# Cross attention in front of a mixture of experts: two heads at a time in the array's halves, constants in order of use, scores of a tile whole

**Profile.** One profiled execution on the slowest core, in us unless ns is written; L12 is line 12 of the kernel. 1 busy time (PEld: TensorE's weight loads), 2 busy tenths in 40 slices (PEclk: granted clock), 3 DMA queues, 4 the chain that ended last, 5 costly groups with the idle time before them and its releaser, 6 DMA issues.

```text
span 1930.8 us, 29263 instructions
## 1 busy us (share of the span) xinstructions
PE 1699.8 (88%) x10064; PEld 1016.3 (53%) x10064; DVE 1310.2 (68%) x2262; ACT 998.5 (52%) x1540; POOL 635.1 (33%) x596
## 2 busy tenths in 40 slices
PE   6888888858799899999999998989999998999857
PEld 1455555534246555555646465655555564645436
DVE  0577778756476767777686767677676867686624
ACT  3343343323456655665656565556656564655532
POOL 0244444541033323333323333233333232333224
PEclk9999999977799999999999999999999999999987
DMA  3244445564465655557555657555565556563330
GB/s 80 74 161 172 166 163 181 204 137 133 109 165 130 179 130 149 144 135 177 129 144 146 175 121 189 129 150 136 138 172 136 146 146 158 122 179 90 125 111 16
DMA packets 150696, 272.61 MB, mean 141 GB/s; under 512 B 26916, under 2 KB 65956, under 8 KB 148388
## 3 DMA queue, kind: packets, MB, share of 16 engines
q1 hardware_dynamic: 150564, 270.91, 52.3%
HBM read 164.41 MB, written 46.66 MB: 109 GB/s over the span
## 4 chain that ended last, share of the span: by engine, by line
PE 49%; DVE 16%; issue 12%; DMA 9%; POOL 6%; ACT 4%; SPq 3%; POOLq 0%; DVEq 0%; ACTq 0%
PE b_shared L1191 10%; PE b_shared L1207 10%; PE b_o L1153 7%; PE b_st L1138 7%; DVE neg_max L1499 6%; PE b_max L1118 5%; DMA z_turned<-o_raw 4%; DMA stack<-shift 2%; POOL w_parts L439 2%; PE b_shared L1166 2%; PE a_bank L229 2%; DMA z_scratch<-rz_turned 1%; PE b_shared L1095 1%; DVE r L1506 1%; DVE stats_b L1502 1%
## 5 line engine op out<-in xcount | busy, mean ns | idle before, releaser
L1499 DVE TENSOR_REDUCE neg_max<-b_max 128x2 f32<-128x1024 f32 x512 | 626.6, 1224 | 311.1 <-PE b_max L1118 306.4
L1333 ACT ACTIVATE prob_b<-b_st 128x1024 f32<-128x1024 f32 x512 | 526.1, 1027 | 468.3 <-PE b_st L1138 467.2
L1118 PE MATMUL b_max<-stack 48*128 48x512 f32 x1024 | 235.4, 455 | 60.8 <-DVE neg_max L1499 50.2
L1153 PE MATMUL b_o<-prob_b,v_aug 128*32 128x512 f32 x2048 | 280.0, 619 | 0.1
L1138 PE MATMUL b_st<-stack 49*128 49x512 f32 x1024 | 260.9, 505 | 19.2 <-ACT prob_b L1333 9.6
L1383 POOL TENSOR_TENSOR rstd_b<-var_eps_b,minus_half 128x1 f32<-128x1 f32 x128 | 91.1, 712 | 554.0 <-DVE var_eps_b L1505 554.0
L1376 POOL TENSOR_TENSOR hid_parts<-hid_full,hid_parts 128x512 fp32r<-128x512 f32 x128 | 168.9, 1320 | 184.3 <-ACT hid_full L1320 184.3
L1138 PEld LDWEIGHTS b_st<-stack 49*128 49x128 f32 x1024 | 98.4, 187 | 235.6 <-ACT prob_b L1333 109.2
L1207 PE MATMUL b_shared<-w,hid_parts 128*128 128x256 f32 x1536 | 205.0, 289 | 0.2 <-ACT hid_full L1320 0.2
L1207 PEld LDWEIGHTS b_shared<-w,hid_parts 128*128 128x128 f32 x1536 | 193.4, 196 | 14.9 <-issue 14.5
L1118 PEld LDWEIGHTS b_max<-stack 48*128 48x128 f32 x1024 | 99.9, 191 | 122.2 <-DVE neg_max L1499 96.9
(11 more groups left out here) (122 smaller groups left out, 2124.5 us busy)
## 6 DMA issues: line engine op xcount, KB each, us to landing
w_a<-w_scratch SPq DMA_DIRECT2D x32, 1024.0 KB, 5.8
stack<-qk_parts SPq DMA_DIRECT2D x256, 128.0 KB, 4.6
w<-w_scratch SPq DMA_DIRECT2D x64, 512.0 KB, 5.3
w_scratch<-w_parts SPq DMA_DIRECT2D x48, 512.0 KB, 3.8
stack<-qk_parts SPq DMA_DIRECT2D x256, 64.0 KB, 4.2
w_b<-w_scratch SPq DMA_DIRECT2D x16, 1024.0 KB, 6.4
w_full<-in_w_all SPq DMA_DIRECT2D x48, 256.0 KB, 3.8
rows<-in_rows SPq DMA_DIRECT2D x16, 768.0 KB, 5.3
```

What stands on the lines that cost most here:

```text
L1118: last = pe.matmul(max_banks[:, k, :], q_stack[stack_rows(h, 0), h // 2, qc * P:(qc + 1) * P], k_stack[stack_rows(h, 0), h // 2, :], start ...
L1153: last = pe.matmul(o_bank[32 * j:32 * j + 32, :], v_aug[:, odd, kc, first:first + VW], prob[:, (s - 1 + j // 2) % RING, j % 2, :], start=( ...
L1333: act.activation(prob[:, s % RING, :, :].rearrange("p n q -> p (n q)"), st_banks[:].rearrange("p n q -> p (n q)"), ACT.Exp).then_inc(prob_ ...
L1499: dve.tensor_reduce(neg_max[:, g, qc, half:HG:2], max_banks[:], X, ALU.max, negate=True).then_inc(max_done, 1)
```

**Timings so far.**

- measured time, median of 3 runs: 1928.78 us (1925.92 to 1934.01)
- the profiled execution's own time: 1932.53 us
- its span: 1930.8 us
- TensorE busy: 1699.8 us (88%)
- VectorE busy: 1310.2 us (68%)
- ScalarE busy: 998.5 us (52%)
- GpSimd busy: 635.1 us (33%)
- mean granted TensorE clock: 0.953

**Reference program.**

```python
def xattn(Q, K, V, W_q, W_k, W_v, W_o):      # 16 heads of 64; ONE k and v head shared by all
    q = (Q @ W_q).reshape(B, Sq, 16, 64).transpose(0, 2, 1, 3)
    k, v = K @ W_k, V @ W_v                  # [8, 64, 64]
    scores = einsum('bhqd,bkd->bhqk', q, k) / sqrt(64)
    scores = where(tril(ones(Sq, Sk)), scores, -1e9)
    attn = softmax(scores)
    out = einsum('bhqk,bkd->bhqd', attn, v).transpose(0, 2, 1, 3).reshape(B, Sq, 1024)
    return out @ W_o
# x: [8, 512, 256], ctx_1024: [8, 64, 256]
x = x + xattn(layernorm(x), ctx_1024, ctx_1024, ...)
x = x + ffn(layernorm(x), ...)               # gate picks 2 of 4 experts by sample; each an encoder layer
```

**Change tried.**

- W_q^T and W_o are stored with the odd heads on partitions 64 to 127 and the even heads on 0 to 63; W_k and W_v are given twice side by side, so that k^T and v^T come out on both halves. The matmuls for G then read rows 0 to 63 for one head and rows 64 to 127 for the next, into two banks of a score buffer; a pair is copied in one instruction, by ScalarE and VectorE in turn. v times W_o takes its odd heads from the upper half.
- The loads are issued in the order ctxT, Wk, Wv, WqT, first tile of x, identity, second tile, Wo, the others, and have three semaphores in place of one.
- TensorE computes both halves of a tile's scores and then turns the attention of the tile before; before, the transposes stood between the halves. The turned attention is copied in two halves with a semaphore count each, and the product with VW begins on the first.
- A buffer of 16 KB per partition is declared and not used, which leaves the layout behind it as before.

```diff
--- before.py
+++ after.py
@@ -80,14 +80,15 @@
 
         ident, colsum, minus_half, colsum_done = (keep[n] for n in ("ident", "colsum", "minus_half", "colsum_done"))
         G = sb("G", [P, C, H, B, SC])
-        WqT = sb("WqT", [DK, H, D])
-        Wo = sb("Wo", [DK, H, D])
+        WqT = sb("WqT", [P, H // 2, D])
+        Wo = sb("Wo", [P, H // 2, D])
+        sb("to_the_end_of_the_stacks", [P, 2, H // 2, D])
         ctxT = sb("ctxT", [P, C, B * SC])
-        kT = sb("kT", [DK, B * SC])
-        Wk = sb("Wk", [P, C, DK])
-        Wv = sb("Wv", [P, C, DK])
-        vT = sb("vT", [DK, B, SC])
-        vT_b = sb("vT_b", [DK, SC])
+        kT = sb("kT", [P, B * SC])
+        Wk = sb("Wk", [P, C, 2 * DK])
+        Wv = sb("Wv", [P, C, 2 * DK])
+        vT = sb("vT", [P, B, SC])
+        vT_b = sb("vT_b", [P, SC])
         VW = sb("VW", [P, M, D])
         xt = sb("xt", [P, T, D])
         xn = sb("xn", [P, 2, D])
@@ -111,10 +112,10 @@
         total = sb("total", [P, H])
         rz = sb("rz", [P, 2, H])
 
-        consts_in = sem("a_consts_in")
+        kv_in, wq_in, rest_in = sem("a_kv_in"), sem("a_wq_in"), sem("a_rest_in")
         x_in = [sem(f"a_x_in{t}") for t in range(T)]
         kv_mm, kv_sb = sem("a_kv_mm"), sem("a_kv_sb")
-        g_mm, g_sb = sem("a_g_mm"), sem("a_g_sb")
+        g_mm, g_sb = sem("a_g_mm"), [sem("a_g_by_act"), sem("a_g_by_dve")]
         vTb_ready = sem("a_vTb_ready")
         vw_mm, vw_sb = sem("a_vw_mm"), sem("a_vw_sb")
         xn_ready, xnT_mm, xnT_sb = sem("a_xn_ready"), sem("a_xnT_mm"), sem("a_xnT_sb")
@@ -151,15 +152,21 @@
         def sync(sp, gates, experts):
             for t in range(T):
                 sp.sem_inc(tile_stored[t], DMA)
-            for t in range(2):
+
+            def load_x(t):
                 sp.dma_start(xt[:, t, :], dram["x"][0, t * P:(t + 1) * P, :]).then_inc(x_in[t], DMA)
+
             for dst, src in ((ctxT, dram["ctxT"].rearrange("(c p) n -> p c n", p=P)),
                              (Wk, dram["Wk"].rearrange("(c p) n -> p c n", p=P)),
-                             (Wv, dram["Wv"].rearrange("(c p) n -> p c n", p=P)),
-                             (WqT, dram["WqT"]), (ident, dram["ident"]), (Wo, dram["Wo"])):
-                sp.dma_start(dst[:], src).then_inc(consts_in, DMA)
-            for t in range(2, T):
-                sp.dma_start(xt[:, t, :], dram["x"][0, t * P:(t + 1) * P, :]).then_inc(x_in[t], DMA)
+                             (Wv, dram["Wv"].rearrange("(c p) n -> p c n", p=P))):
+                sp.dma_start(dst[:], src).then_inc(kv_in, DMA)
+            sp.dma_start(WqT[:], dram["WqT"]).then_inc(wq_in, DMA)
+            load_x(0)
+            sp.dma_start(ident[:], dram["ident"]).then_inc(rest_in, DMA)
+            load_x(1)
+            sp.dma_start(Wo[:], dram["Wo"]).then_inc(rest_in, DMA)
+            load_x(2)
+            load_x(3)
 
             def store_tile(bm, t, n, prefetch):
                 rows = slice(t * P, (t + 1) * P)
@@ -215,20 +222,25 @@
 
         def tensor(pe, gates, experts):
 
-            pe.wait_ge(consts_in, 6 * DMA)
+            pe.wait_ge(kv_in, 3 * DMA)
             for n, w in enumerate((Wk, Wv)):
                 for c in range(C):
-                    last = pe.matmul(bank[n][0:DK, :], w[:, c, :], ctxT[:, c, :], start=(c == 0), stop=(c == C - 1))
+                    last = pe.matmul(bank[n][:], w[:, c, :], ctxT[:, c, :], start=(c == 0), stop=(c == C - 1))
                 last.then_inc(kv_mm, 1)
+            pe.wait_ge(kv_sb, 1)
+            pe.wait_ge(wq_in, DMA)
+
+            for n in range(C * H // 2):
+                c, j = divmod(n, H // 2)
+                if n >= 2:
+                    pe.wait_ge(g_sb[n % 2], n // 2)
+                for k in range(2):
+                    half = slice(DK * k, DK * k + DK)
+                    last = pe.matmul(score_banks[n % 2][:, 512 * k:512 * k + 512], WqT[half, j, c * P:(c + 1) * P],
+                                     kT[half, :], start=True, stop=True)
+                last.then_inc(g_mm, 1)
+            pe.wait_ge(rest_in, 2 * DMA)
             pe.wait_ge(kv_sb, 2)
-
-            for n in range(C * H):
-                c, h = divmod(n, H)
-                if n >= 2:
-                    pe.wait_ge(g_sb, n - 1)
-                pe.matmul(bank[n % 2][:], WqT[:, h, c * P:(c + 1) * P], kT[:], start=True,
-                          stop=True).then_inc(g_mm, 1)
-            pe.wait_ge(g_sb, C * H)
 
             def turn_xn(t, n):
                 pe.wait_ge(xn_ready, n + 1)
@@ -242,7 +254,7 @@
                 if half == 0:
                     pe.wait_ge(xnT_sb, n + 1)
                     if t == 1:
-                        pe.wait_ge(vw_sb, b * 4 + 4)
+                        pe.wait_ge(vw_sb, b * 4 + 2)
                     else:
                         if due(n - 1):
                             pe.wait_ge(shifted, n - 1)
@@ -257,19 +269,23 @@
                 pe.wait_ge(attn_ready, n + 1)
                 pe.wait_ge(attn_ready_dve, n + 1)
                 if due(n):
-                    pe.wait_ge(attnT_sb, n)
+                    pe.wait_ge(attnT_sb, n * 2)
+                if t == 0:
+                    pe.wait_ge(vw_sb, n + 4)
                 if isinstance(n, int) and n in (B * T - 3, B * T - 2):
                     experts.banks_free(n - B * T + 3)
-                for m in range(M):
-                    last = pe.transpose(attnT_bank[:, m, :], attn[:, t % 2, m * P:(m + 1) * P], ident[:])
-                last.then_inc(attnT_mm, 1)
+                for half in range(2):
+                    for m in range(4 * half, 4 * half + 4):
+                        last = pe.transpose(attnT_bank[:, m, :], attn[:, t % 2, m * P:(m + 1) * P], ident[:])
+                    last.then_inc(attnT_mm, 1)
 
             def attend(n):
-                pe.wait_ge(attnT_sb, n + 1)
                 if due(n):
                     pe.wait_ge(x1_ready, n)
-                for m in range(M):
-                    last = pe.matmul(out_bank[:, 0:D], attnT[:, m, :], VW[:, m, :], start=(m == 0), stop=(m == M - 1))
+                for half in range(2):
+                    pe.wait_ge(attnT_sb, n * 2 + (half + 1))
+                    for m in range(4 * half, 4 * half + 4):
+                        last = pe.matmul(out_bank[:, 0:D], attnT[:, m, :], VW[:, m, :], start=(m == 0), stop=(m == M - 1))
                 last.then_inc(out_mm, 1)
 
             def values(b):
@@ -277,7 +293,8 @@
                     for odd in range(2):
                         dst = score_banks[1][64 * odd:64 * odd + SC, 512 * k:512 * k + 512] if k < 2 else \
                             attnT_bank[64 * odd:64 * odd + SC, 4 * k - 8:4 * k - 4, :].rearrange("p m n -> p (m n)")
-                        last = pe.matmul(dst, vT_b[:], Wo[:, 4 * k + odd:4 * k + odd + 3:2, :], start=True, stop=True)
+                        half = slice(DK * odd, DK * odd + DK)
+                        last = pe.matmul(dst, vT_b[half, :], Wo[half, 2 * k:2 * k + 2, :], start=True, stop=True)
                     last.then_inc(vw_mm, 1)
 
             def turn_x2(t, n):
@@ -293,9 +310,9 @@
                 for t in range(T):
                     n = b * T + t
                     scores(b, t, n, 0)
+                    scores(b, t, n, 1)
                     if behind(first, t, 1):
                         turn_attn((t - 1) % T, n - 1)
-                    scores(b, t, n, 1)
                     if not (last and t == T - 1):
                         turn_xn((t + 1) % T, n + 1)
                     if t == 0:
@@ -312,6 +329,8 @@
                         gates.logits(0)
 
             turn_xn(0, 0)
+            for k in range(2):
+                pe.wait_ge(g_sb[k], C * H // 4)
             in_order(pe, steps)
             pe.wait_ge(shifted, B * T)
             for s in range(3):
@@ -337,14 +356,14 @@
 
         def scalar(act, experts):
             act.wait_ge(kv_mm, 1)
-            act.mul(kT[:], bank[0][0:DK, :], float(DK) ** -0.5).then_inc(kv_sb, 1)
+            act.mul(kT[:], bank[0][:], float(DK) ** -0.5).then_inc(kv_sb, 1)
             act.wait_ge(kv_mm, 2)
-            act.copy(vT[:].rearrange("p b s -> p (b s)"), bank[1][0:DK, :]).then_inc(kv_sb, 1)
-            act.wait_ge(kv_sb, 2)
-            for n in range(0, C * H):
-                c, h = divmod(n, H)
+            act.copy(vT[:].rearrange("p b s -> p (b s)"), bank[1][:]).then_inc(kv_sb, 1)
+            for n in range(0, C * H // 2, 2):
+                c, j = divmod(n, H // 2)
                 act.wait_ge(g_mm, n + 1)
-                act.copy(G[:, c, h, :, :].rearrange("p b s -> p (b s)"), bank[n % 2][:]).then_inc(g_sb, 1)
+                act.copy(G[:, c, 2 * j:2 * j + 2, :, :].rearrange("p h b s -> p (h b s)"),
+                         score_banks[0][:]).then_inc(g_sb[0], 1)
 
             def take_xnT(t, n):
                 act.wait_ge(xnT_mm, n + 1)
@@ -353,9 +372,10 @@
```

(20 more changed lines are left out.)

**Outcome.** The kernel now needs 1.4% less time.

The changed kernel took 1906.72 us (median of 4 runs, 1900.02 to 1907.17) against 1931.39 us (median of 4, 1925.92 to 1937.64): a ratio of 0.9858, 95% interval 0.9831 to 0.9885, or 24.7 us by the medians. The profiled execution took 1906.93 us, with a span of 1905.2 us. TensorE is busy 1690.2 us (1699.8 before), the mean granted clock is 0.949 (0.953).

A forecast was written before the change was run, and what follows sets the result against it. It took the opening as bound by the wait for constants and then TensorE in G, and most loop tiles by a GpSimd, VectorE, ScalarE circle. 1928.8 - 23 (opening) - 10 (loop) = 1896 us, range 1884 to 1910 us.

The forecast's parts named there:

- Constants in order of use, 12 us: Opening: waiting only for ctxT, Wk and Wv starts k and v near 6.5 us, G near 13 us; 12 us gained.
- Two heads at once, 11 us: G in the opening: two heads run together on two row halves, evictions set the pace; 18 us instead of 29.
- The loop, 10 us: Attention loop: whole scores help only each sample's fourth tile, about 1.2 us each over eight samples, 10 us.
- The sum carried to the end, 33 us: Whole kernel: 23 us from the opening and 10 from the loop come off 1928.8 us, experts unchanged, giving 1896 us.
- The forecast's slower outcome: Attention and G: later turned attention costs 1 us in each of 32 tiles, halves don't overlap; 1949 us, chance of slower 0.02.

**Why the prediction came true in the time, with two of its steps off.**

The main cause of the measured gain, 24.7 us (and 26.7 us on a second chip), is the opening: the first scores of the attention begin at 31.9 us instead of 56.0, 24.1 us earlier. The whole scores in the loop add 9.2 us. Together the attention ends 33.3 us earlier in the first traces of the two kernels (386.9 us against 420.2), and 31.7 to 33.5 us earlier over two traces of the changed kernel and three of the kernel before. About 5 us of it don't arrive at the end. These shares are read at landmarks in the traces; the times of the whole kernel are too scattered to tell edits of 2 to 12 us apart.

**Constants in order of use, 12 us: right, with the faster loads missed.** The prediction said that k and v would begin at 6.5 us instead of 18.16 because TensorE no longer waits for Wo, the last constant. They begin at 6.11 us. With W_q alone put back on 64 partitions they still begin at 6.02 us, so the new order with its shorter wait brings the 12 us without fast loads of W_q. What the prediction left out is that the loads became faster too. With all constants awaited again, and the rest of the change kept, k and v begin at 12.21 us and not at 18: the faster loads alone would have brought 6 of the 12 us, and the two gains overlap. W_q and W_o were held on 64 partitions and are now spread over 128. With W_q alone back on 64 partitions, the DMA rate from 6 to 10 us fell from 337 GB/s to 167. With all constants awaited as well it fell from 399 to 192, and k and v began at 14.95 us instead of 12.21, for 1 MB. By an estimate from this, two such arrays explain nearly all of the 6 us. The Trainium skill, page "SBUF — State Buffer", section "Door 1: The DMA port swizzle", says that partitions 0 to 63 reach only 8 of the 16 ports and gives 196 GB/s against 328 for 1 MiB. The trace agrees in direction, with a factor of 2.0 to 2.1 in place of 1.7.

**Two heads at once, 11 us: the mechanism was right, the pair's time was too small.** The forecast was a pair at 0.95 us, a turn of pair and VectorE copy at 2.28 us, and 18 us for G. The pair took 1.15 us from its start to its results and the turn 2.46 us. From G's start to the first scores it was 20.6 us, and 30.6 us in the kernel before. The halves do double the rate: in the trace the records of a half start 0.43 us apart whether the other half works or not, and two pairs without a wait took 2.00 us, against 3.46 us for the same eight records on one half. What the forecast had too small is the time until a pair's results are there, for which the copy has to wait. With both heads on the same rows, and pairs, buffers and copies kept, G took 29.1 us, 8.5 us longer, and the attention ended 9.8 us later. So of the 10.0 us gained from G's start to the first scores the halves bring 8.5, and all else that changed there, the larger copies on two engines with it, 1.5.

That the opening as a whole still came out at 24.1 us for a forecast of 23 is in part luck. The forecast left k and v at 6.5 us; they took 5.2 us in both traces of the changed kernel. But their matmuls took 5.4, 5.8 and 6.6 us in three traces of the kernel before and 5.3 to 6.7 us in the edits: the first records, 0.85 us apart, go at half the rate of the later ones, 0.43 us apart, and for how long differs from run to run, though the granted clock reads 1.00 throughout. Another 0.6 us come from v's copy, which no longer stands ahead of G. The Trainium skill, page "TensorEngine Tiling (Array Packing)", section "PSUM Bottleneck", says that tiling speeds up TensorE but not the copies out of PSUM (the memory that matmuls write to), and advises to use both ScalarE and VectorE for them. The trace agrees: TensorE was idle 2.6 us for VectorE's copies, 1.225 us each.

**The loop, 10 us: right, with a small loss that was not foreseen.** The prediction said that a circle of GpSimd, VectorE and ScalarE paces three of four tiles, and that only the fourth waits for the scores, with 1.2 us to gain there. The fourth went from 9.82 us to 8.50, or by as much, in seven of the eight samples (the last gained 0.2 us), 9.4 us in all, and the steady distances of the others stayed within 0.1 us, at 10.27 and 12.87 us. The loop's first distance, which was not in the forecast, became 2.1 us shorter. Against it, two second tiles took 1.5 and 0.7 us more, each behind a first tile in which the granted clock was 0.87 instead of 1.00, in both traces of the changed kernel. With the transposes put back between the halves of the scores the fourth tile took 9.87 us, and the attention ended 8.4 us later. With the turned attention copied whole it stayed at 8.5 us.

**The sum carried to the end, 33 us: the step that failed.** The prediction took the time of the experts' stretch as unchanged, since its code is. In the first traces it took 1518.3 us after the change and 1510.6 before, with 173.5 and 162.3 us of it at 1.2 GHz, the lower of the clock's two levels. A second trace of the unedited changed kernel had 142.4 us at 1.2 GHz and took 1507.7 us; two more of the kernel before had 145.5 and 172.4 us and took 1504.0 and 1517.2 us. So the same stretch varies by 13 us with the granted clock. At 0.33 us of time per us at 1.2 GHz, the 11 us more at 1.2 GHz in these two are 3.7 of the missing 7.7 us. At equal time at 1.2 GHz the kernels lie 27.8 us apart (standard error 1.4), which still leaves some 5 us of the 33 unexplained. They do not look like a draw: the first two of the 16 pairs of a sample and an expert, right behind the attention, took 174.8 and 174.7 us in the two traces of the changed kernel and 169.3, 170.4 and 172.3 us in the three of the kernel before, some 4 us more on average, while the other 14 pairs took 1332.0 and 1342.5 us against 1332.5 to 1343.9. That TensorE's denser order in the attention causes this is not shown: with the old order of the scores the stretch took 1516.9 us and its first two pairs 173.6 us. The cause of these 4 to 5 us stays open.

The forecast's slower outcome, an attention turned later that holds up every tile by 1 us while the halves of G don't overlap (1949 us), is out by both of its conditions: two tiles of 32 got longer by more than 0.2 us, by 2.2 us together, and the halves overlap.

**What to carry to other kernels.**

Before blaming a long wait for constants on their order, read the DMA rate while it lasts: with a weight spread over all 128 partitions the rate was twice that with the weight on 64, and the same layout lets two heads of 64 rows run in the array at once. Either a shorter wait or a faster load may do, and their gains need not add. Two row halves at once doubled the rate of the matmuls here, but a pair's results came only after 1.15 us, and the copies then set the pace, so cost such a turn as the time to the results plus the copy. Where a circle of other engines paces a loop, a new order on TensorE shortens only those tiles in which another engine really waits for it. A gain of 1 to 2% has to be read at landmarks in several traces, since the granted clock moves the rest of the kernel by more than half of a per cent from run to run, and an unchanged stretch behind the change should be split to see where a difference lies.

**What the runs showed of the hardware.**

- While 1 MB was loaded to 64 partitions, the DMA moved 167 and 192 GB/s from 6 to 10 us; with the same array spread over 128 partitions, 337 and 399 GB/s.
- Two fp32 matmuls of 64 rows and 512 columns had their results 1.15 us after their start on two row halves, at a granted clock of 1.00. Without a wait between them, four took 2.00 us on two halves and 3.46 us on one.
- The first matmul records of the kernel started 0.85 us apart and later ones of the same form 0.43 us apart, with a granted clock of 1.00 in both; this slower time made k and v last 5.2 to 6.7 us.
- 1,511 us of unchanged instructions took 1504.0 to 1521.3 us over the traces of this study, with 142 to 174 us of them at 1.2 GHz; the slope over the runs of one chip is 0.33 us per us.
